# A graph network in one kernel: 8 of 56 gathered columns by one-hot products in three layers, and another split of layer 2's products

**Trace summary.** How to read it: one execution, slowest core, us unless ns; L and a number is a source line. 1 busy time by engine, 2 the same in 40 slices (tenths; PEclk the granted TensorE clock), 3 DMA queues, 4 the chain that set the end, 5 groups by cost and what they waited for, 6 DMA issues and landing times.

```text
span 12691.9 us, 88183 instructions
## 1 busy us (share of the span) xinstructions
PE 3973.5 (31%) x21586; PEld 2299.5 (18%) x21586; DVE 5000.0 (39%) x9782; ACT 3117.6 (25%) x10327; POOL 9030.8 (71%) x9050
## 2 busy tenths in 40 slices
PE   2299988000000003666666666500000012000000
PEld 2155544000000002333333333300000001000000
DVE  9533322211111125999999999811010111010101
ACT  0043433000000004777777777600000000000000
POOL 6777776677777777667667667477777776777776
PEclk9966755555555557999999999855555555555555
DMA  3145533011111111111111111011111111111111
GB/s 117 24 57 65 74 52 45 17 27 30 26 29 27 26 33 23 28 29 27 25 29 29 24 29 29 15 24 28 25 28 25 28 21 25 25 28 25 28 25 26
DMA packets 933334, 411.32 MB, mean 32 GB/s; under 512 B 765754, under 2 KB 903751, under 8 KB 932670
## 3 DMA queue, kind: packets, MB, share of 16 engines
q1 hardware_dynamic: 655994, 264.32, 9.7%
q0 software_dynamic: 276928, 142.45, 8.0%
HBM read 236.20 MB, written 169.99 MB: 32 GB/s over the span
## 4 chain that ended last, share of the span: by engine, by line
POOL 53%; issue 23%; DVE 13%; PE 5%; ACT 4%; DMA 1%; DVEq 1%; ACTq 0%; POOLq 0%; SPq 0%
POOL zin L437 35%; POOL ea L437 5%; ACT prod L667 4%; POOL fetched L437 4%; DVE prod L1282 3%; DVE att L1292 3%; PE psum L830 3%; DVE fetched L1292 3%; POOL spread L442 2%; POOL dst_rows L437 2%; POOL att L437 2%; POOL qtemp L437 2%; DVE zout L1042 2%; DVE zin L1067 1%; PE psum L835 1%
## 5 line engine op out<-in xcount | busy, mean ns | idle before, releaser
L437 POOL DMA_INDIRECT zin<-table,idx x6272 | 6091.3, 971 | 2020.6 <-issue 1900.3
L830 PE MATMUL psum<-wz,tz 128*128 128x400 bf16 x6272 | 1487.8, 365 | 1134.2 <-DVE prod L1282 1132.6
L1042 DVE TENSOR_TENSOR_SCAN zout<-psum,carry,zin 128x56 f32<-128x56 f32 (+1 forms) x1792 | 409.3, 310 | 3559.1 <-DMA zin<-table,idx 3559.1
L560 ACT ACTIVATE tz<-psum 128x512 bf16<-128x512 bf16 (+4 forms) x1205 | 856.5, 757 | 2725.7 <-PE psum L853 2121.1
L753 PE MATMUL psum<-ident,carry 128*32 128x128 f32 (+1 forms) x5 | 2.0, 401 | 4152.0 <-DVE carry L1046 4152.0
L667 ACT ACTIVATE prod<-psum,hid 128x48 f32<-128x48 f32 x6272 | 1262.2, 391 | 100.7 <-PE psum L835 80.5
L1282 DVE TENSOR_TENSOR prod<-psum,hid 128x768 f32<-128x768 f32 x1176 | 1081.2, 946 | 229.9 <-ACT hid L677 196.5
L830 PEld LDWEIGHTS psum<-wz,tz 128*128 128x128 bf16 x6272 | 597.4, 104 | 1755.3 <-DVE prod L1282 1264.8
L437 POOL DMA_INDIRECT ea<-table,src_idx x728 | 688.9, 946 | 221.8 <-issue 221.8
L835 PE MATMUL psum<-wz,tz 128*128 128x384 bf16 x3136 | 834.2, 350 | 0.0
L753 PEld LDWEIGHTS psum<-ident,carry 128*32 128x32 f32 (+1 forms) x5 | 0.5, 106 | 4152.8 <-DVE carry L1046 4152.8
(11 more groups left out here) (242 smaller groups left out, 6679.6 us busy)
## 6 DMA issues: line engine op xcount, KB each, us to landing
rows<-zout SPq DMA_DIRECT2D x112, 896.0 KB, 3.8
zin<-table,idx POOLq DMA_INDIRECT x6272, 2.4
rows<-zout SPq DMA_DIRECT2D x28, 952.0 KB, 3.8
spread<-ea SPq DMA_DIRECT2D x33, 784.0 KB
zin<-in_a SPq DMA_DIRECT2D x28, 896.0 KB, 10.3
zin<-spread SPq DMA_DIRECT2D x28, 896.0 KB, 16.5
dst_rows<-spread SPq DMA_DIRECT2D x28, 896.0 KB
ea<-table,src_idx POOLq DMA_INDIRECT x728
```

The costliest lines, as they stand in the source:

```text
L437: return pool.indirect_dma_start(out=dst, out_offset=None, in_=src, in_offset=bass.IndirectOffsetOnAxis(ap=index, axis=0))
L560: return act.activation(dst, src, ACT.Copy)
L830: ins = pe.matmul(y[:, place[j], 1, 0:NB], rows_[1 + r], wz[q][:, NA + r * NB:NA + (r + 1) * NB], start=(r == 0 and q == 0), stop=(r == 1 ...
L1042: ins = scan(o[:, :, f], marks[:, cols(c)], src[:, :, f], carry[:, f:f + 1], op0, op1)
```

**Starting point.**

| | before |
|---|---|
| median of 3 runs | 12687.44 us (12684.13 to 12691.82) |
| the profiled execution | 12693.71 us, span 12691.9 us |
| TensorE busy | 3973.5 us, 31% |
| VectorE busy | 5000.0 us, 39% |
| ScalarE busy | 3117.6 us, 25% |
| GpSimd busy | 9030.8 us, 71% |
| granted TensorE clock, mean | 0.651 |
| indirect DMAs `zin<-table,idx` | 6272 |

**Reference program.**

```python
edge_index = jnp.stack([src, dst])
h = jnp.maximum(_layernorm(x), 0.0)
x = x + _L0(h, edge_index, edge_attr_32, W1, b1, W2, b2)    # MLP of an edge, segment_max
h = jnp.maximum(_layernorm(x), 0.0)
x = x + _L1(h, attn_w, src, dst)                            # softmax over dst of h[src], segment_sum
h = jnp.maximum(_layernorm(x), 0.0)
x = x + _L2(h, src, dst, edge_attr_3, edge_attr_10, edge_weight, W1, W2)
h = jnp.maximum(_layernorm(x), 0.0)
x = x + _L3(h, edge_index, W1, b1, W2, b2)                  # two graph convolutions
# in _L2, for every edge (xs, xv from x[edge_src] and x[edge_dst]; y1, y2 from edge_vec):
h = 2.0 ** 0.5 * relu(emb @ W1 / 10.0 ** 0.5)               # 16 hidden values of an edge
w = (h @ W2 / 16.0 ** 0.5).reshape(E, 7, 16, 8)             # an edge's own weights
# then einsums of xs, xv, y1, y2 with w, tanh gates, segment_sum over edge_dst
# in _L3, twice:
out = segment_sum(norm[:, None] * (x @ W)[row], col, n) + b
```

**Modification.** For layers 1, 3 and 4 the kernel loads the whole table into SBUF, as 7 ways of 128 groups of 14 rows, and splits it into three bf16 parts. GpSimd gathers 48 columns of a chunk. For each of the other 8, ScalarE scales the identity by the number of the group, TensorE multiplies it by ones so that each partition has all 128 numbers, VectorE compares them with the group numbers of the seven ways, TensorE multiplies the one-hot rows by the three parts of the seven ways (21 products), and VectorE multiplies by a one-hot of 14 and sums. The scans of a chunk are done between the picks of the next one. In layer 2 the hidden values of a group of four columns come from products of their own, ahead of the others, with one relu a group, and ScalarE multiplies two columns of four in every second group.

```diff
+PICKS = 8
+POOLED = JC - PICKS
+WAYS, LOW = 7, 14
...
+hot_rows = [dst_rows[:, 448 * q:448 * (q + 1)].bitcast(BF16).rearrange("p (c e) -> p c e", c=WAYS)
+            for q in range(2)]
+ones = dst_rows[:, 896:1024]
+diag = [dst_rows[:, 1024 + P * q:1024 + P * (q + 1)] for q in range(2)]
+low_hot = [dst_rows[:, 1280 + PICKS * LOW * q:1280 + PICKS * LOW * (q + 1)].rearrange(
+    "p (r v) -> p r v", r=PICKS) for q in range(2)]
+lines = [hid[:, q, :] for q in range(2)]
+shown_p = [bank[q][:, 0:P] for q in range(2)]
+picked_p = [bank[4 + q] for q in range(2)]
...
+    def load_whole(k):
+        sp.wait_ge(sem("table_stored"), 16 * NGR * (k + 1))
+        sp.dma_start(whole(k).rearrange("p (c v) -> p c v", c=WAYS),
+                     table[k][0:P * WAYS * LOW].rearrange("(c m v) w -> m c (v w)", c=WAYS, m=P)
+                     ).then_inc(sem("whole_loaded"), 16)
...
-            for j in range(JC):
+            for j in range(POOLED):
...
+    def split_whole(k, n):
+        act.wait_ge(sem("whole_loaded"), 16 * n)
+        hi, mid, lo = thirds(k)
+        t = whole(k).rearrange("p (c v) -> p c v", c=WAYS)
+        copy(hi, t).then_inc(sem("whole_high"), 1)
+        act.wait_ge(sem("whole_rest"), n)
+        copy(mid, t).then_inc(sem("whole_mid"), 1)
+    def show_diagonal(k, q, odd):
+        after(act, sem(f"shown{k}"), q - 1)
+        act.activation(diag[odd], ident[:, :], ACT.Copy,
+                       scale=high_of[:, slice(q, q + 1) if isinstance(q, int) else bass.ds(q, 1)]
+                       ).then_inc(sem(f"diagonal{k}"), 1)
+    def show_chunk(k, c, then=None):
+        for r in range(PICKS):
+            show_diagonal(k, c * PICKS + r + 1, (r + 1) % 2)
+            if r == 4 and then:
+                then()
...
@@ step2, scalar @@
         if at:
-            relu2(at, 0)
-            relu2(at, 1)
+            relu2(at)
         if behind(i, b, c, s, 0):
             n = c * NG + s
             act.wait_ge(sem("transposed2"), n + 1)
             after(act, sem("column2"), G * (n - 1))
             copy(tz_b[:, s % 2, :, 0:2, :].rearrange("p j s e -> p j (s e)"), turned01)
             copy(tz_b[:, s % 2, :, 2, :], turned2).then_inc(sem("transposed_copied2"), 1)
-        if at:
-            relu2(at, 2)
         nxt = next_split(b, c, s)
         if nxt and s % 2 == 0:
             split_high(*nxt)
         elif nxt:
             split_mid(*nxt)
         if at:
-            relu2(at, 3)
             _, _, cc, g = at
             n = cc * NG + g
-            act.wait_ge(sem("relu2"), G * n + 4)
+            act.wait_ge(sem("relu2"), n + 1)
             after(act, sem("summed2"), 2 * n)
+            if g % 2:
+                act.wait_ge(sem("column2"), G * n + 3)
+                scale_tile(g, 2).then_inc(sem("act_wide2"), 1)
             act.wait_ge(sem("column2"), G * n + 4)
-            by_hidden = [t.rearrange("p a (o k) -> p a o k", k=16) for t in
-                         (prod[:, 3].rearrange("p (a o) -> p a o", a=2), y[:, place[3], :, 0:NA])]
-            for k in range(16):
-                ins = act.activation(by_hidden[0][:, :, :, k], by_hidden[1][:, :, :, k], ACT.Copy,
-                                     scale=hid[:, 0, 48 + k:49 + k])
-            ins.then_inc(sem("act_product2"), 1)
+            scale_tile(g, 3).then_inc(sem("act_product2"), 1)
...
+    def scale_tile(g, j):
+        to, of = [t.rearrange("p a (o k) -> p a o k", k=16) for t in
+                  (prod[:, j].rearrange("p (a o) -> p a o", a=2), y[:, place[j], :, 0:NA])]
+        for k in range(16):
+            ins = act.activation(to[:, :, :, k], of[:, :, :, k], ACT.Copy,
+                                 scale=hid[:, g % 2, 16 * j + k:16 * j + k + 1])
+        return ins
+    def relu2(at):
         _, _, cc, g = at
-        act.wait_ge(sem("hidden2"), G * (cc * NG + g) + j + 1)
-        act.activation(hid[:, 0, 16 * j:16 * (j + 1)], y[:, place[j], 1, 3 * P:NB], ACT.Relu
-                       ).then_inc(sem("relu2"), 1)
+        act.wait_ge(sem("hidden2"), cc * NG + g + 1)
+        after(act, sem("product2"), vector_products(cc, g - 1) if g else vector_products(cc, 0) - 2)
+        act.activation(hid[:, g % 2, 0:16 * G], hidden_p, ACT.Relu).then_inc(sem("relu2"), 1)
...
+    def show(k, q, odd):
+        pe.wait_ge(sem(f"diagonal{k}"), q + 1)
+        after(pe, sem(f"onehot{k}"), q - 1)
+        pe.matmul(shown_p[odd], ones, diag[odd], start=True, stop=True).then_inc(sem(f"shown{k}"), 1)
+    def pick(k, q, odd):
+        pe.wait_ge(sem(f"onehot{k}"), q + 1)
+        after(pe, sem(f"chosen{k}"), q - 1)
+        n = LOW * table_w[k]
+        for way in range(WAYS):
+            for third in range(3):
+                ins = pe.matmul(picked_p[odd][:, 0:n], hot_rows[odd][:, way, :], thirds(k)[third][:, way, :],
+                                start=(way == 0 and third == 0), stop=(way == WAYS - 1 and third == 2))
+        ins.then_inc(sem(f"picked{k}"), 1)
+    def pick_layer(k, n):
+        pe.wait_ge(sem("whole_split"), n)
+        show(k, 0, 0)
+        def body(i, b, c):
+            for r in range(PICKS):
+                show(k, c * PICKS + r + 1, (r + 1) % 2)
+                pick(k, c * PICKS + r, r % 2)
+        chunks(pe, body)
+    pick_layer(1, 1)
...
@@ step2, tensor @@
+            hidden(at)
             columns(at, 0)
         if behind(i, b, c, s, 0):
             n = c * NG + s
             if s % 2 == 0:
                 pe.wait_ge(sem("split2"), c * NV + s // 2 + 1)
             after(pe, sem("transposed_copied2"), n)
+            after(pe, sem("relu2"), n)
             for j in range(G):
                 for q in range(3):
                     to = turned01[:, j, q * P:(q + 1) * P] if q < 2 else turned2[:, j]
         if at:
             columns(at, 1)
+    def hidden(at):
+        _, _, cc, g = at
+        pe.wait_ge(sem("transposed_copied2"), cc * NG + g + 1)
+        for j in range(G):
+            for q in range(2):
+                ins = pe.matmul(hidden_p[:, 16 * j:16 * (j + 1)], tz_b[:, g % 2, j, 2],
+                                wz[q][:, NA + NB + 3 * P:NA + 2 * NB], start=(q == 0), stop=(q == 1))
+        ins.then_inc(sem("hidden2"), 1)
     def columns(at, half):
         _, _, cc, g = at
-        m = cc * NG + g
-        if half == 0:
-            pe.wait_ge(sem("transposed_copied2"), m + 1)
+        m, done = cc * NG + g, vector_products(cc, g)
         for j in range(2 * half, 2 * half + 2):
             if j == 3:
                 after(pe, sem("act_product2"), m)
+            elif j == 2:
+                pe.wait_ge(sem("product2"), done + 1)
+            elif j == 1:
+                after(pe, sem("product2"), done - g % 2)
+            elif g % 2:
+                pe.wait_ge(sem("product2"), done)
             else:
-                after(pe, sem("product2"), 3 * m + (0, -1, 1)[j])
+                after(pe, sem("act_wide2"), NG // 2 * cc + g // 2)
             rows_ = [tz_b[:, g % 2, j, q] for q in range(3)]
             for r in range(2):
                 for q in range(2):
-                    ins = pe.matmul(y[:, place[j], 1, 0:NB], rows_[1 + r],
-                                    wz[q][:, NA + r * NB:NA + (r + 1) * NB],
+                    ins = pe.matmul(y[:, place[j], 1, 0:NA], rows_[1 + r],
+                                    wz[q][:, NA + r * NB:NA + r * NB + 3 * P],
                                     start=(r == 0 and q == 0), stop=(r == 1 and q == 1))
-            ins.then_inc(sem("hidden2"), 1)
             for q in range(2):
                 ins = pe.matmul(y[:, place[j], 0, 0:NA], rows_[0], wz[q][:, 0:NA],
                                 start=(q == 0), stop=(q == 1))
...
+    def split_whole(k, n):
+        hi, mid, lo = thirds(k)
+        t = whole(k).rearrange("p (c v) -> p c v", c=WAYS)
+        dve.wait_ge(sem("whole_high"), n)
+        mark(tt(t, t, hi, ALU.subtract), "whole_rest", n)
+        dve.wait_ge(sem("whole_mid"), n)
+        mark(tt(lo, t, mid, ALU.subtract), "whole_split", n)
+    def one_hot(k, q, odd):
+        dve.wait_ge(sem(f"shown{k}"), q + 1)
+        after(dve, sem(f"picked{k}"), q - 1)
+        tt(hot_rows[odd], shown_p[odd].unsqueeze(1).broadcast_to([P, WAYS, P]),
+           part_row[:, :].unsqueeze(2).broadcast_to([P, WAYS, P]), ALU.is_equal
+           ).then_inc(sem(f"onehot{k}"), 1)
+    def choose(k, b, c, r, w):
+        q, n, odd = c * PICKS + r, LOW * table_w[k], r % 2
+        dve.wait_ge(sem(f"picked{k}"), q + 1)
+        if r == 0:
+            dve.wait_ge(sem(f"low_hot{k}"), c + 1)
+        line = lines[odd][:, 0:LOW * w].rearrange("p (v w) -> p v w", w=w)
+        tt(line, picked_p[odd][:, 0:n].rearrange("p (v w) -> p v w", v=LOW)[:, :, 0:w],
+           low_hot[b][:, r, :].unsqueeze(2).broadcast_to([P, LOW, w]), ALU.mult
+           ).then_inc(sem(f"chosen{k}"), 1)
+        dve.wait_ge(sem(f"chosen{k}"), q + 1)
+        dve.tensor_reduce(zrow(b, table_w[k])[:, POOLED + r, 0:w], line.rearrange("p v w -> p w v"),
```

(103 more changed lines are left out.)

101 lines of the change are left out of this document (70 added, 31 removed).

**Estimate beforehand.** GpSimd's gathers were taken to bound layers 1, 3 and 4 and to stay the limit. From 12687 us, 850 saved, 20 for splitting the table and 60 for layer 2 added, gave 11917, rounded to 11920 us; range 11720 to 12180.

**Effect.** New time over old: 0.9501, so faster.

| | before | after |
|---|---|---|
| median | 12689.24 us (12684.13 to 12691.82, 4 runs) | 12052.49 us (12041.30 to 12075.32, 4 runs) |
| ratio to before | | 0.9501, 95% interval 0.9485 to 0.9517 |
| the profiled execution | 12693.71 us, span 12691.9 us | 12075.32 us, span 12073.5 us |
| TensorE, VectorE busy | 3973.5, 5000.0 us | 7306.3, 6700.4 us |
| ScalarE, GpSimd busy | 3117.6, 9030.8 us | 3834.4, 8419.2 us |

What follows compares the result with a forecast made beforehand.

Steps and rivals of the forecast that it cites:

- GpSimd's gathers set the pace: Layers 1, 3 and 4: gathers at 1.26 us each are the limit; 672 fewer save 850 us.
- splitting the table: Preparing the table for the picks: costs perhaps 20 us in all that is not hidden.
- The picks fit: Layers 1, 3, 4: TensorE's 51 us and VectorE's 18 us beside 12 of scans fit a chunk's remaining 60 us.
- The half clock: Pick stages: clock stays at 0.5, a chunk takes 76 us instead of 70, kernel near 13200 us; slower given 0.05.
- the layer's loss at 60 us: Layer 2: a step grows from 8.5 us by 0.15 us, times 392 steps, 60 us.
- The terms of work: Layer 2, a step: VectorE loses half a product, 0.47 us; ScalarE goes from 6.3 to 7.4 us.
- The wait for the transposes: Layer 2: ScalarE's relu comes ahead of the 12 transposes it waits for next, 0.83 us.
- VectorE's 0.5 us of waiting for the relu: Layer 2: VectorE loses the 0.5 us a step that it waited for the relu.
- ScalarE's extra product: Layer 2: ScalarE gains half a product a step, 16 activations in 3.2 us, so 1.6 us.

**Why the prediction was right on the whole and wrong in layer 2.**

The kernel went from 12689 to 12052 us. The forecast was 11920 us, 132 us less, with a range of 11720 to 12180 that holds the result.

**The gathers.** The prediction said that GpSimd's gathers set the pace of layers 1, 3 and 4, and that 672 fewer would give 672 x 1.26 = 850 us, with 20 us lost to splitting the table. This was right and is the main cause of the result: the three layers together became 887 us shorter. With 8 of 56 gathers left out in the kernel before and nothing put in their place it took 11784 us, against 11811 us for the kernel that picks these columns by one-hot products and leaves layer 2 as it was. Two small terms were off, both in favour of the change. The table's split cost nearly nothing: with it and the picks the three layers are 7 us longer in all than without either. And some pauses went with the gathers: waits of GpSimd in the second convolution, in 1800 us before and then in 1100 us after (total, number, longest in us):

```profile
engine line waited for: us in total, times, longest us
POOL zin L437 <- issue: 455.9, 1425, 2.0
```

```profile
POOL zin L487 <- issue: 268.7, 882, 0.3
```

Before, the longest pause is 2 us: in the timeline one such pause stands ahead of every 112th gather, once in a pass of the loop over two chunks. With 96 gathers a pass there is none, and 1425 gathers at the 0.305 us of issue that the others have leave 455.9 - 434.6 = 21 us for the pauses. The timeline of a layer shows 13 of them, 1.7 us longer than the usual issue each, 22 us. With 224 gathers at 1.25 us, 280 us, that is 302 us a layer, where the three layers became 295 to 296 us shorter.

**The picks fit.** For the one-hot products and sums that replace a gather, a pick, the prediction allowed 0.28 us a product, 6.4 us a pick and 51 us a chunk, within the 60 us of 48 gathers. They took 0.21 us a product, 4.2 to 4.8 us a pick in a burst, and some 36 us a chunk in the first convolution. VectorE took 2.6 us a pick (1.08 + 0.62 + 0.92), where 2.3 had been allowed. The half clock that was the strongest rival did not come: the granted clock was 0.81 in the first convolution and 0.84 in layer 1, a mean between stretches at 1.2 and at 2.4 GHz, since TensorE rests while VectorE waits for gathers. In the first convolution after, a burst that follows a rest of 23 us takes 5.49 us for its first 21 products, the following ones 4.15 us; the granted clock was 0.50 in the 5 us in which it began, 0.79 in the next 5 and 1.00 after them.

**Layer 2.** This is the step that failed, in size. The change lets ScalarE multiply a second column of four in every second step of layer 2, and rectify the hidden values of a group at once and early. The prediction put a step at "about 8.5 us, up to 8.8" and the layer's loss at 60 us. The step took 9.2 us, and the layer lost 284 us. The terms of work had been about right: VectorE's products took 0.42 us less a step where 0.47 was said, and ScalarE was busy for 7.3 us a step where 7.4 was said. The waits were not. The wait for the transposes behind the early relu was put at 0.83 us a step, which with 7.4 makes 8.2 and not 8.5, and it was 1.37 us. VectorE's 0.5 us of waiting for the relu was taken to go, and it became 1.27 us (428.8/338). What was wrong under both was the mean. It spread ScalarE's extra product over two steps, 1.6 us each; but the steps come in two kinds, and what ScalarE saves in one it can't spend in the other. ScalarE in layer 2 of the changed kernel:

```profile
start us, us, engine line op out<-in xcount [idle before <-releaser]
6036.95 0.34 ACT L763 ACTIVATE hid<-psum 128x64 f32<-128x64 f32 x1
6038.39 1.51 ACT L610 ACTIVATE tz<-psum 128x1024 bf16<-128x1024 bf16 x2 [1.09 <-PE psum L933]
...
6041.16 6.26 ACT L754 ACTIVATE prod<-psum,hid 128x48 f32<-128x48 f32 x32
6047.01 0.49 ACT L763 ACTIVATE hid<-psum 128x64 f32<-128x64 f32 x1
6048.59 1.51 ACT L610 ACTIVATE tz<-psum 128x1024 bf16<-128x1024 bf16 x2 [1.09 <-PE psum L933]
...
6050.72 3.21 ACT L754 ACTIVATE prod<-psum,hid 128x48 f32<-128x48 f32 x16
6053.65 0.36 ACT L763 ACTIVATE hid<-psum 128x64 f32<-128x64 f32 x1
```

From relu to relu, a step with two products takes 6036.95 to 6047.01 = 10.1 us, and the next, with one, 6047.01 to 6053.65 = 6.6 us. That is 8.4 us a step, near the forecast, and it is what the pair takes where ScalarE waits for nothing but the transposes. Over the layer it is more: in ScalarE's timeline from 5000 to 7400 us, 130 steps with two products take 9.9 to 14.1 us, 10.9 in the mean, and 130 with one take 7.5 us in the mean, 9.2 us together. VectorE at the same time as the lines above:

```profile
start us, us, engine line op out<-in xcount [idle before <-releaser]
6037.33 0.96 DVE L1509 TENSOR_TENSOR prod<-psum,hid 128x768 f32<-128x768 f32 x1
...
6039.87 0.95 DVE L1509 TENSOR_TENSOR prod<-psum,hid 128x768 f32<-128x768 f32 x1
...
6042.52 4.12 DVE L1480 TENSOR_TENSOR zout<-qtemp,att 128x448 f32<-128x448 f32 x3
...
6047.53 0.96 DVE L1509 TENSOR_TENSOR prod<-psum,hid 128x768 f32<-128x768 f32 x1 [0.61 <-ACT hid L763]
...
6050.07 1.81 DVE L1509 TENSOR_TENSOR prod<-psum,hid 128x768 f32<-128x768 f32 x2
```

VectorE's load is the other way round: in the long ScalarE step it has two products, after which it needs the next group's relu, and in ScalarE's short step it has three. The hidden values are double-buffered, but the relu stands behind both products in ScalarE's order, so VectorE can't start the next group early and bank the time. A step costs what the slower engine needs in it, and the slow one changes hands. In the stretch above VectorE has the outputs of the last chunk to combine, 4.12 us, and so waits only 0.61 us; in steps without such work the wait reaches 4.9 us. And where VectorE's other work comes ahead of its products it holds ScalarE up: the long step from 5058.85 us took 13.4 us, with 1.62 us of ScalarE's waiting at the split of the next inputs and 1.45 us at its products, and at its end VectorE waited 4.25 us for the relu.

The runs show that the second product is the loss. With VectorE given all three products back and the early relu kept, the kernel took 11804 us, 248 us less, though VectorE then has more to do. With half of that second product left out it took 11855 us: 80% of the loss went with half of the work, as it would if the loss comes from the unevenness and not from the mean. With the hidden values moved to another bank, so that the transposes wait for no relu, the kernel took 11970 us, only 83 us less: the wait of 1.37 us a step fell to 0.06 us, but ScalarE's wait at its products grew from 0.31 to 1.21 us (105.2/338 and 366.9/304), and where it had no wait at all the long step was still 9.0 us of unbroken work. The order of the relu as such was not the loss: with one product it makes no difference (11804 us early, 11811 us as before), and with two it saves 203 us (12052 against 12255), as VectorE then waits less for the relu. That the uneven steps make the second product dear is read from the timelines and fits these runs; a second product spread evenly over all steps, which would show it, was not tried, nor was the next group's relu put ahead of ScalarE's products.

That the transposes wait for the relu at all comes from where the hidden values lie, in the PSUM bank that the transposes write. The Trainium skill, "PSUM — Partial Sum Buffer", section "PSUM bank collisions raise a hardware error", says that TensorE and ScalarE must not access one bank and quadrant at the same time, so the wait could not be dropped alone; no run here shows such a collision, and the run that took the wait away moved the values to another bank.

ScalarE's product could also have been priced from a rule. The Trainium skill, "ScalarE: Activation LUTs", section "Rules for kernel authors", budgets about 0.3 us for an ACTIVATE (with its bias as a pointer operand) and 0.83 ns an element. For 16 of 48 elements that is an estimate of 5.4 us. The trace has 3.21 us for such a train, 0.20 us each, and the measurement decides.

TensorE's granted clock in layer 2 fell from 0.92 to 0.86, and its products there took 0.245 us for 384 columns where they took 0.238 for 400. This is a second part of the loss that the prediction left out. TensorE and ScalarE in two steps of the changed kernel:

```profile
6000.20 0.83 PE L933 MATMUL psum<-ident_b,ea 128*128 128x128 bf16 x12 [1.34 <-ACT hid L763]
6001.15 1.51 ACT L610 ACTIVATE tz<-psum 128x1024 bf16<-128x1024 bf16 x2 [1.09 <-PE psum L933]
...
6007.18 0.82 PE L968 MATMUL psum<-wz,tz 128*128 128x384 bf16 x4 [3.54 <-ACT prod L754]
...
6011.24 1.44 PE L933 MATMUL psum<-ident_b,ea 128*128 128x128 bf16 x12 [1.15 <-ACT hid L763]
...
6012.80 1.51 ACT L610 ACTIVATE tz<-psum 128x1024 bf16<-128x1024 bf16 x2 [1.70 <-PE psum L933]
```

At 6000 us the granted clock is 1.00, 2.4 GHz, the 12 transposes take 0.83 us and ScalarE waits 1.09 us for them. Then TensorE stands 3.54 us while ScalarE multiplies, the granted clock falls to 0.50, 1.2 GHz, the next 12 transposes take 1.44 us and ScalarE waits 1.70 us. Not every such rest does it: at 6044.43 us one of 3.77 us ends, and the next 12 transposes take 0.83 us. As an estimate, the mean wait of 1.37 us less 1.09 us, times 392 steps, is 110 us, the most that the clock can have cost by this wait. No run holds the clock: it came back to 0.92 and 0.93 in each run in which the step shortened to 8.6 us or less, so how much of the 248 us is the clock's stays open.

**What to carry to other kernels.**

When work moves from a full engine to one with slack in every second step only, add up each step by itself: here a mean of 7.4 us of ScalarE's work hid steps of 10.1 us and more, 10.9 in the mean, and layer 2 lost 284 us. Test such a change apart from a large gain made beside it, for 637 us faster concealed that one half was worth 887 us and the other was a loss. Work put on idle engines behind a queue of fixed-rate gathers was free to within 7 us by the layers' lengths (27 by the medians) in 672 picks, where a chunk of it took 36 us and a chunk of gathers 60 us; how near the two can come was not tried.

**What the runs showed of the hardware that was not expected.**

An indirect DMA of GpSimd cost 1.25 us (944 ns and 0.30 us of issue) whatever the other engines did in layers 1, 3 and 4, but a loop pass of 112 of them also had one pause of 2.0 us, and one of 96 had none. In layer 2, where GpSimd has tensor operations too and a pass is 112 gathers in both kernels, a gather took 1.06 us and the longest issue was 1.2 us. The pause was there with 56 gathers a chunk and gone with 48, with picks or without them; why, no run tells. And in layer 2 ScalarE's 32 activations in a row took 6.26 us where 16 took 3.21, so joining the two products saved nothing.
